# Grouped pass: the placement into slots behind the ranking of the following part, and VectorE's additions in turn with that part's marks

## The chip, the cores and the metric

The kernel runs on one core of one Trainium2 chip. The metric is the device time of one execution in microseconds (us); less is better. The kernel before was timed three times: 14748.55, 14740.11 and 14746.53 us.

## What is computed

Four graph layers over 12500 nodes with 64 features and 400000 edges, one behind the other, each as x = x + layer(relu(layernorm(x))):

```python
h = jnp.maximum(_layernorm(x, axis=-1), 0.0)
x = x + _L0_gnn_ref(h, edge_index, L0_gnn_w_i, L0_gnn_w_j)   # attention: softmax over each node's edges
x = x + _L1_gnn_ref(h, edge_index)                           # normalised sum over neighbours
x = x + _L2_gnn_ref(edge_index, h)                           # three rounds of such sums
x = x + _L3_gnn_ref(h, edge_attr_64, edge_weight, edge_weight_n2, Wq, Wk, Wv, src, dst)
```

Every layer sums over edges by node (`segment_sum`). The kernel does not sum edge by edge: it first sorts the edges into blocks of 128 nodes and then works with one-hot matrices and matrix products. The change lies in that sorting, the grouped pass.

## The kernel before

The stages of the program are: loading and preparing (to 625 us); **the grouped pass** (L1620 to L1695 on VectorE); the strips, which build the edge counts between blocks and the first layer from them; the second layer; the three rounds of the third; and the last layer, which reads the edges in their sorted order from the file `fileA`.

The grouped pass takes the edges in 416 parts (`NPP`) of 8 tiles (`PT`) of 128 edges, or 4 groups (`PG`) of two tiles. 104 iterations (`ITERS`) run over four parts each (`NPART`, the loop variable q); first and last iteration are written out, the others are a hardware loop (`turns`). For part n = 4 i + q:

- SyncE (`load_ends`, L670) loads the ends of the edges, `recB`, with four DMAs into one of four buffers, once the keys of part n - 4 are done (s_key). After each iteration it issues eight more loads for one part that GpSimd scatters into `fileA` (`load_scatter`).
- VectorE, `keys_by_tile` (L1625 to L1652): the names of the edges relative to the group's node (`names`, L1633), their low digits (`lodw`, L1637), the key (`key_v`, L1639), the one-hot keys of the part (`ohkey0`, L1644; this sets s_key), and then two **marks** (`marked`, L1650, r = 0 and 1): the one-hot keys times the digits. The marks wait for the part's own keys and for the placement of part n - 2 (s_placed), whose marks lie in the same buffer.
- TensorE, `rank_tiles` (L992): for each of four groups k the **ranking**, seven matrix products of the one-hot keys with triangular matrices, added up in PSUM bank k % 2 (`behind`, `across`, `ahead`; the products stand at L960). The group sets s_place.
- ScalarE, `read_ranks` (L1209): for each group two activations (L1219) that read the bank and sum it into `rank`; sets s_seen. TensorE may write the bank again only then. `rank` has two buffers, and the first group of part n waits for s_slot, the hot slots of part n - 2.
- VectorE, `slots_of` (L1654 to L1670): a cast of the ranks to positions (`posI`, L1659, s_posw, for GpSimd's scatters), `rank_up` (L1662), `rank_lo` (L1666), and the one-hot **hot slots** (`hot_slot`, L1669, s_slot).
- TensorE, `into_slots` (L978): the **placement**, 16 products (L987) of the hot slots with the marks into bank 6 or 7; sets s_placed. It stands in the middle of the ranking of the part behind it, after its group k = 1.
- VectorE, `keep_slots` (L1672 to L1682): loads four window numbers into registers (L1675), waits for the placement, and makes four **additions** (L1682) of the bank into the table `slots`. Each waits by s_kept for the one in front of it, since two may hit the same window.

VectorE's order in step n (`sort`, L1684) is: keys and marks of part n + 1, additions of part n - 1, cast and hot slots of part n:

```python
def sort(i):
    for q in range(NPART):
        if part_after(i, q, 1):
            keys_by_tile(*part_after(i, q, 1))
        if part_before(i, q, 1):
            keep_slots(*part_before(i, q, 1))
        slots_of(i, q)
```

No scheduler moves anything: each engine runs its instructions in the order written.

Of the kernel before, what the change touches and what calls it, by code (L numbers as in the profile page):

```python
# [20 lines left out]
ALU = mybir.AluOpType  # L21
# [11 lines left out]
def gnn_four_layers(nc, x, src, dst, edge_attr, edge_weight, edge_weight2, w_i, w_j, Wq, Wk, Wv, out):  # L33
# [4 lines left out]
    NBLK = -(-N // P)  # L38
# [6 lines left out]
    PT, PG = 8, 4  # L45
    NPART = 4
    SR = 4
    most = E // GROUP + NBLK
    ITERS = -(-most // (NPART * PG * 2 * SR)) * (2 * SR)
# [77 lines left out]
    with ExitStack() as ctx:  # L127
# [448 lines left out]
        def part_before(i, q, k):  # L576

            return (i, q - k) if q >= k else None if isfirst(i) else (i - 1, q - k + NPART)
# [334 lines left out]
        def _(pe):  # L913
# [78 lines left out]
            def rank_tiles(i):  # L992
                for q in range(NPART):
                    n = i * NPART + q
                    for k in range(PG):
                        r = k % 2
                        g = n * PG + k
                        if not (isfirst(i) and q == 0 and k < 2):
                            pe.wait_ge(s_seen, g - 1)
                            behind(r, q if k >= 2 else q - 1, k - 2)  # L1000
                        if k == 0:
                            if not (isfirst(i) and q == 0):
                                across(r, q - 1, PG - 1)
                            pe.wait_ge(s_key, n + 1)
                        else:
                            across(r, q, k - 1)
                        ahead(r, q, k)
                        if k == 1 and part_before(i, q, 1):
                            into_slots(*part_before(i, q, 1))

            turns(pe, ITERS, rank_tiles)
            into_slots(ITERS - 1, NPART - 1)
# [186 lines left out]
        def _(act):  # L1199
# [9 lines left out]
            def read_ranks(i):  # L1209
                for q in range(NPART):  # L1210
                    n = i * NPART + q
                    for k in range(PG):
                        act.wait_ge(s_place, n * PG + (k + 1))
                        if k == 0 and not (isfirst(i) and q < 2):
                            act.wait_ge(s_slot, n - 1)
                        if not (isfirst(i) and q == 0 and k < 2):
                            act.wait_ge(s_seen, n * PG + (k - 1))
                        for j in range(JT):
                            a = nc.scalar.activation(junk[:, k % 2 * JT + j, :], bank[k % 2][:, j * KB:j * KB + KB], ACT.Relu,  # L1219
                                                     bias=below[:, 0:1], accum_out=rank[:, q % 2, JT * k + j:JT * k + j + 1])  # L1220
                        a.then_inc(s_seen, 1)
# [116 lines left out]
        def _(v):  # L1338
# [283 lines left out]
            def by_group(of, width):  # L1622
                return of.rearrange("p (g t) -> p g t", t=JT).unsqueeze(2).broadcast_to((P, PG, width, JT))

            def keys_by_tile(i, q):  # L1625
# [16 lines left out]
                if not (first or second):  # L1642
                    v.wait_ge(s_place, n * PG - 2)
                nc.vector.tensor_tensor(ohkey0[:, q % 2, :, :, :], rep_key.unsqueeze(1).broadcast_to((P, PG, KB, JT)),  # L1644
                                        by_group(key_v[:, q % 2, :], KB), ALU.is_equal).then_inc(s_key, 1)
                v.wait_ge(s_key, n + 1)
                if not (first or second):
                    v.wait_ge(s_placed, n - 1)
                for r in range(2):
                    a = nc.vector.tensor_tensor(marked[:, q % 2, r, :, :, :], ohkey0[:, q % 2, :, 0:NBLK, :],  # L1650
                                                by_group(lodw[:, r, :], NBLK), ALU.mult)
                a.then_inc(s_bin, 1)  # L1652

            def slots_of(i, q):  # L1654

                n = i * NPART + q
                first = isinstance(n, int) and n == 0
                v.wait_ge(s_seen, n * PG + PG)
                nc.vector.tensor_copy(posI[:, bass.ds(n * PT, PT)], rank[:, q % 2, :]).then_inc(s_posw, 1)  # L1659
                if not first:  # L1660
                    v.wait_ge(s_up, n * 2)
                nc.vector.tensor_scalar(rank_up[:, :], rank[:, q % 2, :], -63.5, FLOOR128, ALU.add, ALU.add).then_inc(s_up, 1)  # L1662
# [6 lines left out]
                nc.vector.tensor_tensor(hot_slot[:, q % 2, :, :, :], rep_slot.unsqueeze(1).broadcast_to((P, PG, P, JT)),  # L1669
                                        by_group(rank_lo[:, :], P), ALU.is_equal).then_inc(s_slot, 1)  # L1670

            def keep_slots(i, q):  # L1672

                n = i * NPART + q
                v.load(wreg, blkW[0:1, bass.ds(i * (NPART * PG) + q * PG, PG)])  # L1675
                w = [v.snap(r, min_val=0, max_val=NW - 1) for r in wreg]
                v.wait_ge(s_placed, n + 1)
                for k in range(PG):
                    if not (isinstance(n, int) and n * PG + k == 0):
                        v.wait_ge(s_kept, n * PG + k)  # L1680
                    here = slots[:, bass.ds(w[k], 1), :].rearrange("p w a -> p (w a)")
                    nc.vector.tensor_tensor(here, here, bank[6 + q % 2][:, k * NBLK:k * NBLK + NBLK], ALU.add).then_inc(s_kept, 1)  # L1682

            def sort(i):  # L1684
                for q in range(NPART):
                    if part_after(i, q, 1):
                        keys_by_tile(*part_after(i, q, 1))
                    if part_before(i, q, 1):
                        keep_slots(*part_before(i, q, 1))
                    slots_of(i, q)  # L1690

            keys_by_tile(0, 0)
            turns(v, ITERS, sort, last=1)
            keep_slots(ITERS - 1, NPART - 1)
            v.wait_ge(s_kept, NPP * PG)  # L1695
            nc.vector.tensor_scalar(all_slots, all_slots, plain_f[:, 0:1], None, ALU.mult).then_inc(s_dve, 1)
            v.wait_ge(s_dve, nth())
# [445 lines left out]
```

## Time and profile before

| | us |
|---|---|
| median of three timed runs | 14746.53 |
| lowest, highest | 14740.11, 14748.55 |
| the profiled execution | 14785.84 |
| its span, first to last instruction | 14784.1 |
| busy: TensorE products / VectorE / GpSimd / ScalarE | 10870.6 / 8901.2 / 7950.2 / 4565.7 |

The trace is of the profiled execution; the 1.7 us between its time and its span lie around the program. Busy times are sums over the whole span, and the stages have different limits, so a change in one stage is read from that stage's part of the trace. In the trace PE is TensorE (PEld its weight loads), DVE VectorE, ACT ScalarE, POOL GpSimd and SP SyncE; a q behind the name means its queue, the instructions that compute nothing.

### The profile page before, as it was taken

The page shows a single profiled execution, that of the slowest core. Times are in us where ns is not written, and L with a number is a line of the kernel's source. Part 1 is how long each engine was busy: PE and PEld are TensorE (multiplying, and loading weights), DVE is VectorE, ACT ScalarE, POOL GpSimd, SP SyncE. Part 2 cuts the span into 40 slices and gives each one's busy share as a digit, 9 for nine tenths or more (in the row PEclk, how much of TensorE's full clock was granted, in tenths as well). Part 3 has the DMA queues.
Part 4 walks back from the last instruction along what each step waited for, and adds up shares of the span by engine and source line. Part 5 has one row for each costly group of instructions (what it writes and reads, how often), then busy time and mean ns, then how long its engine had stood idle before and what let it go on. Part 6 is the DMA issues. An engine that isn't in the chain of part 4 may idle for free.

```text
span 14784.1 us, 346590 instructions
## 1 busy us (share of the span) xinstructions
PE 10870.6 (74%) x110544; PEld 9587.7 (65%) x110545; DVE 8901.2 (60%) x17797; ACT 4565.7 (31%) x15049; POOL 7950.2 (54%) x7913
## 2 busy tenths in 40 slices
PE   5266666688888886799677676785777777777775
PEld 5255555566666665788655555664777777777775
DVE  9777777799999999899811111003444444444443
ACT  0155555555555554799600000001111111111111
POOL 0143434344444444688855555102777777777774
PEclk8699889999999998999899999996565555565555
DMA  9711111143434333211399999993222222222225
GB/s 354 95 31 31 31 31 31 32 141 136 138 137 138 137 133 119 47 32 32 81 386 387 371 387 377 392 406 112 76 76 75 76 76 76 76 76 76 76 76 53
DMA packets 2067650, 2072.94 MB, mean 140 GB/s; under 512 B 1358023, under 2 KB 1599305, under 8 KB 2057164
## 3 DMA queue, kind: packets, MB, share of 16 engines
q1 hardware_dynamic: 1494492, 759.83, 19.2%
q10 hardware_dynamic: 359536, 973.13, 17.2%
q0 software_dynamic: 212992, 332.69, 9.0%
q8 instruction: 258, 4.23, 0.1%
q14 instruction: 372, 3.05, 0.1%
HBM read 1453.81 MB, written 610.89 MB: 140 GB/s over the span
## 4 chain that ended last, share of the span: by engine, by line
DVE 21%; DMA 20%; issue 19%; PE 18%; POOL 13%; SPq 4%; DVEq 3%; ACT 2%; ACTq 1%; POOLq 0%
DMA area<-countfile 15%; POOL area L909 13%; DVE area L1742 5%; DVE area L1930 3%; PE bank L987 3%; PE bank L1175 2%; PE bank L1120 2%; DMA area<-fileA 2%; PE bank L1077 2%; PE bank L960 2%; PE bank L1158 2%; DMA area<-table,area 2%; ACT area L1219 2%; DVE area L1669 2%; DVE area L1726 2%
## 5 line engine op out<-in xcount | busy, mean ns | idle before, releaser
L790 POOL DMA_INDIRECT fileA<-area,posS x3328 | 4049.6, 1217 | 1279.1 <-issue 934.3
L909 POOL DMA_INDIRECT area<-table,area x3328 | 3380.1, 1016 | 1959.3 <-DMA area<-fileA 991.1
L1120 PE MATMUL bank<-area 128*128 128x128 f16 x28812 | 1969.6, 221 | 787.1 <-DMA area<-countfile 694.7
L1120 PEld LDWEIGHTS bank<-area 128*128 128x128 f16 x28812 | 1625.7, 98 | 1131.1 <-DMA area<-countfile 1058.3
L1175 PE MATMUL bank<-area 128*128 x6656 | 1526.5, 424 | 1111.8 <-DVE area L2087 1108.5
L1175 PEld LDWEIGHTS bank<-area 128*128 128x128 f32 x6656 | 1450.4, 330 | 1176.1 <-issue 1176.1
L1039 PE MATMUL bank<-area 128*128 128x261 f16 x9604 | 1959.7, 282 | 173.3 <-DVE area L1742 171.2
L784 POOL COPY posS<-area 128x8 int32 x416 | 148.3, 357 | 3480.3 <-DMA area<-fileB 3480.0
L1253 ACT ACTIVATE area<-bank 128x512 f16<-128x512 f32 (+1 forms) x2450 | 1441.7, 588 | 1221.2 <-PE bank L1023 1218.7
L1041 PE MATMUL bank<-area 128*128 128x131 f16 x9604 | 1811.2, 225 | 3.3 <-issue 3.1
L1742 DVE SCALAR_TENSOR_TENSOR area<-area,nsj 128x512 f16<-128x512 f32 (+1 forms) x2450 | 1665.2, 736 | 44.1 <-ACT area L1253 41.3
L1329 ACT COPY area<-bank 128x512 f32<-128x512 f32 x832 | 446.7, 589 | 4021.3 <-PE bank L1165 4021.3
L2076 DVE TENSOR_TENSOR area<-area 128x512 f32<-128x512 f32 x416 | 290.4, 698 | 2126.9 <-DMA area<-table,area 2126.9
L1998 DVE TENSOR_REDUCE total<-bank 128x64 f32<-128x128 f32 x294 | 71.9, 286 | 2339.1 <-PE bank L1120 2307.9
L1219 ACT ACTIVATE area<-bank,below 128x99 f32<-128x99 f32 x3328 | 1099.9, 341 | 1228.8 <-PE bank L960 1217.3
L1267 ACT CAST area<-bank 128x512 f16<-128x512 f32 (+1 forms) x2450 | 1198.7, 650 | 175.3 <-PE bank L1077 161.9
L1039 PEld LDWEIGHTS bank<-area 128*128 128x128 f16 x9604 | 951.0, 99 | 449.0 <-DVE area L1742 279.5
L1158 PEld LDWEIGHTS bank<-area 128*128 128x128 f32 x6656 | 1206.3, 279 | 4.2 <-DVE area L2087 4.2
L1158 PE MATMUL bank<-area 128*128 128x64 f32 x6656 | 1185.3, 356 | 4.0 <-DVE area L2087 4.0
L1023 PE MATMUL bank<-area 128*128 128x256 bf16 x4802 | 975.8, 283 | 268.6 <-DVE area L1726 229.1
L1077 PE MATMUL bank<-area 128*128 128x128 bf16 x9604 | 948.2, 219 | 197.5 <-DVE area L1930 192.4
L1041 PEld LDWEIGHTS bank<-area 128*128 128x128 f16 x9604 | 953.1, 99 | 44.4
(287 smaller groups left out, 17823.4 us busy)
## 6 DMA issues: line engine op xcount, KB each, us to landing
area<-countfile ACTq DMA_DIRECT2D x2058, 448.0 KB
countfile<-area SPq DMA_DIRECT2D x686, 448.0 KB
fileA<-area SPq DMA_DIRECT2D x64, 1742.0 KB, 40.8
area<-fileA SPq DMA_DIRECT2D x416, 268.0 KB
area<-in_edge_attr SPq DMA_DIRECT2D x1664, 64.0 KB
fileA<-area,posS POOLq DMA_INDIRECT x3328
area<-table,area POOLq DMA_INDIRECT x3328
recB<-fileB SPq DMA_DIRECT2D x1664, 7.0 KB
```

The lines of the kernel that those rows point to most:

```text
L790: pool.indirect_dma_start(fileA, bass.IndirectOffsetOnAxis(ap=posS[:, r, t:t + 1], axis=0), rowA[:, r, t, :], None).then_inc(s_scA[r], 16)
L909: pool.indirect_dma_start(gat[:, q, t, :], None, table[LAST], bass.IndirectOffsetOnAxis(ap=rec[:, q, t, A_IDX:A_IDX + 1].bitcast(I32), axi ...
L1039: nc.tensor.matmul(bank[2 * t + h][:, 0:HG], gbuf[:, u, t, cols], HP[:, a, 0:HG], start=(a == 0), stop=(a == NBLK - 1))
L1041: mm = nc.tensor.matmul(bank[4 + t][:, h * HC:h * HC + HC], cst[:, c % 2, t, u, cols], HP[:, a, 0:HC], start=False, stop=(a == NBLK - 1), ...
L1077: mm = nc.tensor.matmul(ct_bank(jj)[:, at:at + P], hotD[:, buf, w % WCH // 2, h * P:h * P + P, w % 2], hotS[:, buf, w % WCH // 2, :, w % 2 ...
L1120: mm = nc.tensor.matmul(bank[2 * par + h][:, 0:XW], cring[:, k % RINGC, j, h * P:h * P + P], X2[p % 2][:, a, :, :].rearrange("p k f -> p ( ...
L1158: mm = nc.tensor.matmul(bank[4 + q % 2][:, k * F:k * F + F], left[:, t, :], right[:, t, :], start=(t % JT == 0), stop=(t % JT == JT - 1))
L1175: mm = nc.tensor.matmul(bank[2][:, t * F:t * F + F], ohT[:, t, :], q_sb[:, bass.ds(blocks[t // JT], 1), :].rearrange("p b f -> p (b f)"), ...
L1219: a = nc.scalar.activation(junk[:, k % 2 * JT + j, :], bank[k % 2][:, j * KB:j * KB + KB], ACT.Relu, bias=below[:, 0:1], accum_out=rank[:, ...
L1253: nc.scalar.activation(cst[:, c % 2, 0:wins, u, :], bank[6 + a % 2][:, 0:wins * WIN].rearrange("p (t n) -> p t n", t=wins), ACT.Copy, accu ...
L1267: nc.scalar.copy(cts[:, jj % CTR, 0:2 * ws, :].rearrange("p t n -> p (t n)"), ct_bank(jj)[:, 0:ws * WIN]).then_inc(s_ct, 1)
L1742: nc.vector.scalar_tensor_tensor(gbuf[:, u, 0:wins, :], srow[:, par, 0:wins, :], nsj[:, a:a + 1], cst[:, c % 2, 0:wins, u, :], ALU.is_ge, ...
```

## The change

On TensorE the placement of part n - 1 moves from behind group 1 of the ranking of part n to behind group 3. On VectorE the marks are taken out of `keys_by_tile`; each of the first two additions is followed by one mark, the third by the cast to positions. `slots_of` moves in front of `keep_slots`, so that step n is: keys of n + 1, hot slots of n, additions of n - 1 with the marks of n + 1 and the cast of n between them. ScalarE's wait before it overwrites a rank buffer is now for the cast (s_posw), which has become the buffer's last reader.

```diff
--- before.py
+++ after.py
@@ -1005,8 +1005,8 @@
                         else:
                             across(r, q, k - 1)
                         ahead(r, q, k)
-                        if k == 1 and part_before(i, q, 1):
-                            into_slots(*part_before(i, q, 1))
+                    if part_before(i, q, 1):
+                        into_slots(*part_before(i, q, 1))
 
             turns(pe, ITERS, rank_tiles)
             into_slots(ITERS - 1, NPART - 1)
@@ -1212,7 +1212,7 @@
                     for k in range(PG):
                         act.wait_ge(s_place, n * PG + (k + 1))
                         if k == 0 and not (isfirst(i) and q < 2):
-                            act.wait_ge(s_slot, n - 1)
+                            act.wait_ge(s_posw, n - 1)
                         if not (isfirst(i) and q == 0 and k < 2):
                             act.wait_ge(s_seen, n * PG + (k - 1))
                         for j in range(JT):
@@ -1643,20 +1643,26 @@
                     v.wait_ge(s_place, n * PG - 2)
                 nc.vector.tensor_tensor(ohkey0[:, q % 2, :, :, :], rep_key.unsqueeze(1).broadcast_to((P, PG, KB, JT)),
                                         by_group(key_v[:, q % 2, :], KB), ALU.is_equal).then_inc(s_key, 1)
+
+            def wait_marks(i, q):
+
+                n = i * NPART + q
                 v.wait_ge(s_key, n + 1)
-                if not (first or second):
+                if not (isinstance(n, int) and n < 2):
                     v.wait_ge(s_placed, n - 1)
-                for r in range(2):
-                    a = nc.vector.tensor_tensor(marked[:, q % 2, r, :, :, :], ohkey0[:, q % 2, :, 0:NBLK, :],
-                                                by_group(lodw[:, r, :], NBLK), ALU.mult)
-                a.then_inc(s_bin, 1)
+
+            def mark(q, r):
+                return nc.vector.tensor_tensor(marked[:, q % 2, r, :, :, :], ohkey0[:, q % 2, :, 0:NBLK, :],
+                                               by_group(lodw[:, r, :], NBLK), ALU.mult)
+
+            def place(i, q):
+                nc.vector.tensor_copy(posI[:, bass.ds((i * NPART + q) * PT, PT)], rank[:, q % 2, :]).then_inc(s_posw, 1)
 
             def slots_of(i, q):
 
                 n = i * NPART + q
                 first = isinstance(n, int) and n == 0
                 v.wait_ge(s_seen, n * PG + PG)
-                nc.vector.tensor_copy(posI[:, bass.ds(n * PT, PT)], rank[:, q % 2, :]).then_inc(s_posw, 1)
                 if not first:
                     v.wait_ge(s_up, n * 2)
                 nc.vector.tensor_scalar(rank_up[:, :], rank[:, q % 2, :], -63.5, FLOOR128, ALU.add, ALU.add).then_inc(s_up, 1)
@@ -1669,7 +1675,7 @@
                 nc.vector.tensor_tensor(hot_slot[:, q % 2, :, :, :], rep_slot.unsqueeze(1).broadcast_to((P, PG, P, JT)),
                                         by_group(rank_lo[:, :], P), ALU.is_equal).then_inc(s_slot, 1)
 
-            def keep_slots(i, q):
+            def keep_slots(i, q, between):
 
                 n = i * NPART + q
                 v.load(wreg, blkW[0:1, bass.ds(i * (NPART * PG) + q * PG, PG)])
@@ -1680,18 +1686,37 @@
                         v.wait_ge(s_kept, n * PG + k)
                     here = slots[:, bass.ds(w[k], 1), :].rearrange("p w a -> p (w a)")
                     nc.vector.tensor_tensor(here, here, bank[6 + q % 2][:, k * NBLK:k * NBLK + NBLK], ALU.add).then_inc(s_kept, 1)
+                    between(k)
 
             def sort(i):
                 for q in range(NPART):
-                    if part_after(i, q, 1):
-                        keys_by_tile(*part_after(i, q, 1))
-                    if part_before(i, q, 1):
-                        keep_slots(*part_before(i, q, 1))
+                    new, old = part_after(i, q, 1), part_before(i, q, 1)
+                    if new:
+                        keys_by_tile(*new)
                     slots_of(i, q)
 
+                    def beside(k):
+                        if new and k < 2:
+                            if k == 0:
+                                wait_marks(*new)
+                            a = mark(new[1], k)
+                            if k == 1:
+                                a.then_inc(s_bin, 1)
+                        if k == 2:
+                            place(i, q)
+
+                    if old:
+                        keep_slots(*old, beside)
+                    else:
+                        for k in range(PG):
+                            beside(k)
+
             keys_by_tile(0, 0)
+            wait_marks(0, 0)
+            mark(0, 0)
+            mark(0, 1).then_inc(s_bin, 1)
             turns(v, ITERS, sort, last=1)
-            keep_slots(ITERS - 1, NPART - 1)
+            keep_slots(ITERS - 1, NPART - 1, lambda k: None)
             v.wait_ge(s_kept, NPP * PG)
             nc.vector.tensor_scalar(all_slots, all_slots, plain_f[:, 0:1], None, ALU.mult).then_inc(s_dve, 1)
             v.wait_ge(s_dve, nth())
```

VectorE, the loop's step in the grouped pass, before: two marks (L1650), the load of the window numbers (L1675, L1676), the four additions (L1682; the ISA rows are their waits), the cast (L1659):

```order
L1650 TENSOR_TENSOR area<-area,lodw 128x784 x2
L1675 TENSOR_LOAD area
L1676 ISA
L1682 ISA
L1682 TENSOR_TENSOR area<-area,bank 128x98
L1682 ISA
L1682 TENSOR_TENSOR area<-area,bank 128x98
L1682 ISA
L1682 TENSOR_TENSOR area<-area,bank 128x98
L1682 ISA
L1682 TENSOR_TENSOR area<-area,bank 128x98
L1659 CAST area<-rank 128x8
```

The same place in the changed kernel, with its line numbers (L1675 hot slots, L1681 the load, L1688 additions, L1655 marks, L1659 cast):

```order
L1675 TENSOR_TENSOR area<-area,rank_lo 128x1024
L1681 TENSOR_LOAD area
L1682 ISA
L1688 ISA
L1688 TENSOR_TENSOR area<-area,bank 128x98
L1655 TENSOR_TENSOR area<-area,lodw 128x784
L1688 ISA
L1688 TENSOR_TENSOR area<-area,bank 128x98
L1655 TENSOR_TENSOR area<-area,lodw 128x784
L1688 ISA
L1688 TENSOR_TENSOR area<-area,bank 128x98
L1659 CAST area<-rank 128x8
```

The hot slots now stand in front of the load, and between any two additions there is another instruction.

TensorE, one step of the loop, as a difference; L960 are the ranking's products, L981 and L983 the waits of the placement, L987 the placement. It leaves this place, between the last product of group 1 and the first of group 2:

```order
 L960 MATMUL bank<-area,before 128x198
-L981 ISA
-L983 ISA
-L987 MATMUL bank<-area 128x98 x16
 L999 REGISTER_ALU
 L960 MATMUL bank<-area,upto 128x198
```

and stands here, between group 3 and the first group of the following part:

```order
 L960 MATMUL bank<-area,before 128x198
+L981 ISA
+L983 ISA
+L987 MATMUL bank<-area 128x98 x16
 L999 ISA
 L960 MATMUL bank<-area,upto 128x198
```

The rows of the other engines read the same in both kernels but for ScalarE's semaphore.

## Rows read from the trace of the kernel before

**Rows 1.** Busy time by stretch: PE, PEld, DVE, ACT, POOL, granted clock, DMA share, GB/s

```profile
625.00:2960.00 2335.00, 1597.78 (x18296) 1352.65 (x18296) 1731.73 (x5825) 1193.15 (x6656) 931.50 (x1144) 0.90 0.18 32
10240.00:14784.00 4544.00, 3384.24 (x16783) 3302.31 (x16781) 2048.03 (x4207) 474.16 (x930) 3378.70 (x3327) 0.59 0.31 74
```

**Rows 2.** Timeline, VectorE, one part of the pass: start us, duration us, instruction

```profile
1537.61 0.26 DVE L1682 TENSOR_TENSOR area<-area,bank 128x98 f32 x1 [0.15 <-DVE area L1682]
1537.84 0.17 DVE L1659 CAST area<-rank 128x8 f32 x1
1537.95 0.17 DVE L1662 TENSOR_SCALAR rank_up<-rank 128x8 f32<-128x8 f32 x1
1538.16 0.17 DVE L1666 SCALAR_TENSOR_TENSOR rank_lo<-rank_up,rank 128x8 bf16<-128x8 f32 x1
1538.36 0.69 DVE L1669 TENSOR_TENSOR area<-area,rank_lo 128x1024 bf16<-128x1024 bf16 x1
1538.97 0.16 DVE L1633 TENSOR_TENSOR names<-recB,area 128x8 f32<-128x8 f32 x1
...
1539.52 0.57 DVE L1644 TENSOR_TENSOR area<-area,key_v 128x792 bf16<-128x792 bf16 x1
1540.22 1.04 DVE L1650 TENSOR_TENSOR area<-area,lodw 128x784 bf16<-128x784 bf16 x2
1541.72 0.26 DVE L1682 TENSOR_TENSOR area<-area,bank 128x98 f32 x1 [0.47 <-issue]
1542.14 0.26 DVE L1682 TENSOR_TENSOR area<-area,bank 128x98 f32 x1 [0.15 <-DVE area L1682]
...
1543.18 0.17 DVE L1659 CAST area<-rank 128x8 f32 x1
```

**Rows 3.** Who waited for whom, 625 to 2960 us: total us, times, longest

```profile
PE bank L987 <- DVE area L1669: 632.6, 415, 2.1
DVE area L1682 <- DVE area L1682: 192.5, 1238, 0.2
DVE area L1650 <- PE bank L987: 67.0, 121, 0.8
```

**Rows 4.** Groups of instructions, 625 to 2960 us: busy us, mean ns, idle before

```profile
L1650 DVE TENSOR_TENSOR area<-area,lodw 128x784 bf16<-128x784 bf16 x832 | 436.0, 565 | 96.0 <-PE bank L987 67.0 <-DVE area L1644 1.7
L1682 DVE TENSOR_TENSOR area<-area,bank 128x98 f32 x1664 | 428.0, 257 | 410.7 <-issue 215.5 <-DVE area L1682 192.5 <-PE bank L987 2.7
```

**Rows 5.** Lines 1675 and 1676, VectorE's queue: ns min/median/max, first and last start

```profile
L1675 DVEq TENSOR_LOAD <-area x416: 959/966/1207, 633.2 to 2955.7; - x139
L1676 DVEq FUSED_REGOPS  x416: 120/120/176, 634.4 to 2956.7; - x139
```

**Rows 6.** Timeline, placement on TensorE and first reads of groups on ScalarE, two stretches

```profile
1505.50 0.91 PE L987 MATMUL bank<-area 128*128 128x98 bf16 x16 [1.12 <-DVE area L1669]
1507.00 0.34 ACT L1219 ACTIVATE area<-bank,below 128x99 f32<-128x99 f32 x1 [1.83 <-PE bank L960]
...
1507.65 0.34 ACT L1219 ACTIVATE area<-bank,below 128x99 f32<-128x99 f32 x1
...
1508.65 0.34 ACT L1219 ACTIVATE area<-bank,below 128x99 f32<-128x99 f32 x1 [0.24 <-PE bank L960]
...
1533.30 1.45 PE L987 MATMUL bank<-area 128*128 128x98 bf16 x16 [1.88 <-DVE area L1669]
...
1535.78 0.34 ACT L1219 ACTIVATE area<-bank,below 128x99 f32<-128x99 f32 x1 [3.49 <-PE bank L960]
...
1536.77 0.34 ACT L1219 ACTIVATE area<-bank,below 128x99 f32<-128x99 f32 x1 [0.23 <-PE bank L960]
```

**Rows 7.** Busy time by stretch (columns of rows 1), two neighbouring stretches of 4 us

```profile
1528.00:1532.00 4.00, 3.12 (x42) 2.60 (x39) 2.91 (x9) 2.53 (x15) 3.08 (x4) 1.00 0.17 33
1532.00:1536.00 4.00, 2.70 (x27) 2.57 (x28) 3.06 (x9) 0.51 (x3) 1.71 (x2) 0.67 0.08 19
```

**Rows 8.** Waits of SyncE's own queue, 625 to 2960 us

```profile
SPq L676 <- DVE area L1644: 516.4, 192, 3.5
```

**Rows 9.** Line 665, SyncE's loads for scatters: ns min/median/max, first and last start

```profile
L665 SPq DMA_DIRECT2D area<-in_edge_attr x1664: 548/549/13371, 632.4 to 9299.2; - x185
```

## Prediction

> **What bounds the kernel now.** The change touches one stage, the grouped pass, so I first asked where that pass lies and which engine sets its pace. The busy time by stretch [rows 1] puts it between 625 and 2960 us: 2335 us for 416 parts, 5.61 us a part. No engine is full by its busy share (VectorE 1732 of 2335 us, TensorE 1598, ScalarE 1193), so a share does not name the bound; the order of VectorE's instructions does. In one part's timeline [rows 2] every VectorE row starts as soon as the one in front allows: cast at 1537.84, next cast at 1543.18, 5.34 us. The four additions (L1682, 257 ns each) stand 0.41 us apart, and two instructions that do not wait for each other stand closer: last addition to cast 0.23, hot slots to names 0.61 for an instruction of 0.69. The additions wait for VectorE's own semaphore s_kept. The waits say the same [rows 3]: in the pass VectorE waits for its own additions 192.5 us (1238 times), for the slot placement (L987) 67.0 us, and TensorE waits for VectorE's hot slots 632.6 us. So VectorE's program order is the bound and TensorE is mostly ahead of its work, but blocked: it is in order, and stands at the placement while the second half of a ranking is queued behind.
>
> The other 0.27 us of the mean 5.61 over the 5.34 of an undisturbed part are 67.0/416 = 0.16 of waits for the placement and 0.11 that I leave unexplained (loop ends, longer rows); the new order keeps that 0.11.
>
> **VectorE's new part, gap by gap.** Nothing is computed less; the same 14 instructions a part stand in another order, and the question is which start-to-start gaps change. From rows 2:
> - names to keys: 0.55, as before.
> - keys to rank_up: the marks waited for the keys' own semaphore (0.70). rank_up reads other data, made by ScalarE long before, and so needs no such wait. A 570 ns instruction followed by one without a wait: two marks (mean 565 ns [rows 4]) fill 1.04 us, so the second starts 0.475 behind the first. I take 0.48.
> - rank_up to rank_lo 0.21, rank_lo to hot slots 0.20, as before.
> - hot slots to the first addition: in between stands the load of four window numbers into registers. It takes 0.966 us and 0.120 for the arithmetic behind it [rows 5], 1.09 in all, and that fits the distance of second mark to first addition (1.50 - 0.475 = 1.03), so it starts with the instruction in front of it and not at its end. Behind the hot slots: 1.09.
> - addition to mark 0.23 (like addition to cast), mark to addition 0.48, both twice: 1.42. The own wait of an addition is over before the mark in front of it is.
> - third addition to cast 0.23, cast to fourth addition 0.41 - 0.23 = 0.18 (this one wait stays in part), fourth addition to the next names 0.23.
>
> The sum is 0.55 + 0.48 + 0.41 + 1.09 + 1.42 + 0.64 = 4.59 us against 5.34. With the 0.11: 4.70. What VectorE still waits for is priced from the other engines.
>
> **TensorE and ScalarE.** ScalarE reads pairs of tiles at 0.65 us a pair when a ranking's result is there, and 1.65 us from the pair of one bank to the next of that bank (1507.00 to 1508.65) [rows 6]. A part is at most two such turns and one placement (0.91): 4.21 us, and less, as the placement runs beside ScalarE's last pair. That is under 4.70, so at 2.4 GHz TensorE follows. The keys of part n+1 are ready 1.1 us into VectorE's step n, and their last rank about 0.5 + 1.65 + 2 x 0.65 = 3.5 us later; rank_up asks for it 4.70 us after that time, 1.2 us of slack. The additions want a placement that ends 3 us before them. The granted clock is not whole, though: 0.90 over the pass [rows 1], and single stretches of 4 us lie at 0.67 [rows 7], that is, partly at 1.2 GHz. There a pair of reads takes 0.99 us and the placement 1.45 [rows 6], a part 4 x 0.99 + 1.45 = 5.4 us. About one part in four or five meets such a stretch, is 0.7 us late and has 1.2 us of slack. Before, that cost 0.16 us a part, since the marks waited for a placement of the same step; now I take 0.03 (bounds 0 and the 0.16 of before).
>
> 4.73 us a part, then, against 5.61: 0.88 x 416 = **366 us less**.
>
> **What must keep up with it.** SyncE issues 24 loads for every four parts. It waits 516.4 us for the keys [rows 8], so it works (2335 - 516.4)/416 = 4.37 us a part. Below 4.73, so it is not the next bound, but it is a floor: no gain can exceed 1.24 x 416 = 516 us. GpSimd's scatters take one part in four of the pass and wait for their loads. The rest of them runs until their last load at 9299 us, 940 us before the last stage reads the file [rows 9, 1]; earlier by one amount, both keep their distance. The cast that GpSimd, and now ScalarE (s_posw), wait for comes about 0.5 us after the place it had in the step; GpSimd scatters it parts later, and ScalarE overwrites that rank buffer two parts on, so neither is held. The end of the pass has a hand-over: the last scatter starts with SyncE's loads, and pass and scatter end closer together. I allow 2 us.
>
> The sum goes against the profiled execution, 14785.8 us: 14785.8 - 366 + 2 = 14421.8. The median of the timed runs shown is 39.3 us below the profiled one, so the median becomes 14746.5 - 364 = **14382.5 us**.
>
> **A rule that speaks against this.** The trace shows an addition followed after 0.41 us by another and after 0.23 by the cast [rows 2]; the distance depends on the wait. The Trainium skill, VectorE: DVE Perf Modes, "The DRAIN you can't avoid", says that the next operation starts only when the pipe has emptied and that a semaphore between two operations costs nothing extra; it advises to save operations, not semaphores. The rows speak against it for these operations, and the same page says that an operation that is not held starts earlier.
>
> **The rivals.**
> 1. *Only waits for TensorE go.* Each VectorE instruction keeps its full distance whatever stands behind it: additions 0.41, marks their time. Then alternation saves nothing, and the 0.16 us of waits for the placement are all: 67 us, 14680. By the rule just quoted it would be this. Against it: 0.23 to the cast, and 0.475 from mark to mark. Chance 0.05.
> 2. *SyncE sets the pace.* If half of its 516 us of waits are not free time but latency between key and load, its work is 4.99 us a part: saves 258 us, 14488. For it: its margin is 0.36 us a part and small. Chance 0.07.
> 3. *TensorE slower.* If its clock sits at 1.2 GHz most of the pass, 5.4 us a part: saves 87 us, 14660. Against it: it will be busy for more of each us than now. Chance 0.05.
> 4. *Slower.* An addition reads PSUM, a mark SBUF. If each change from one to the other costs as much as an addition's wait for itself, full duration plus 0.15 us, the new order has more such changes than the old: addition to mark 0.41, mark to addition 0.72, both twice, the last three gaps 0.41 each, keys to rank_up 0.72, and a part is 0.55 + 0.72 + 0.41 + 1.09 + 2.26 + 1.23 = 6.26 if all pay, 5.7 if cast and names keep their 0.23 and 0.18. That is 5.67, with the 0.11 5.78: 0.17 x 416 = 71 us slower, 14817. It decides from 0.23 us a change on (the 0.91 between 5.61 and 4.70 over the four new changes between addition and mark). Against it: addition to cast, PSUM to SBUF, costs 0.23. Chance 0.03.
> 5. *The gain is there but is given back behind the pass*, where the strips meet later loads: nothing on the rows shows such a meeting; it would be within 0.2%. Chance 0.03.
>
> **How the numbers follow.** Forecast 0.77. It runs from 4.55 us a part (the load overlaps more, no waits, 441 us saved: 14306) to 4.95 (0.16 us of waits as before and 0.06 for the longer gaps of other parts: 275 saved, 14472). Rival 2 is just above; the range takes it in: 14300 to 14500, about 0.82 of the chance. A measurement of this kernel tells 0.2% from nothing, 29 us. Faster by more: the forecast and rivals 1 to 3, 0.94. Within it: 0.03. Slower: 0.03.
>
> **What would show it.** Right: the pass ends near 2595 us; VectorE's wait for its own additions drops from 1238 times to 416 at most; marks stand 0.23 behind an addition and additions 0.48 behind a mark; the wait for the placement nearly goes; TensorE's 632.6 us of waiting for the hot slots goes to waiting for the keys; the granted clock stays at 0.9 or above; SyncE's waits shrink to about 150 us. Wrong: additions 0.41 or more behind the mark's end (rivals 1, 4), VectorE waiting for recB (2), a clock near 0.5 in the pass (3), or a pass shorter by 366 and a span that is not (5).

## The result, and the profile after

| us | before | changed |
|---|---|---|
| median | 14747.12 (4 runs) | 14529.18 (4 runs) |
| lowest, highest | 14740.11, 14748.55 | 14524.05, 14530.2 |
| ratio | | 0.9852, 95% interval 0.9835 to 0.987 |

The changed kernel is faster by 218 us, 1.5%. The forecast was 364 us, with a range from 14300 to 14500 us. The direction holds, the size does not.

The busy time by stretch of the changed kernel, for the pass and for the last stage (columns as in [rows 1]):

```profile
608.00:2727.00 2119.00, 1496.64 (x18296) 1256.16 (x18296) 1612.28 (x5823) 1182.35 (x6656) 898.03 (x1144) 0.94 0.20 35
9980.00:14522.00 4542.00, 3395.48 (x16787) 3313.04 (x16787) 2056.75 (x4209) 474.12 (x930) 3366.09 (x3328) 0.59 0.30 74
```

The grouped pass takes 2119 us instead of 2335, which is 216 of the 218 us between the medians; the last stage holds the same work in the same time (GpSimd 3366 us busy, 3379 before). The granted clock of the pass rose from 0.90 to 0.94. The two profiled spans differ by 262 us, 44 more than the medians, since the profiled execution of before was 39 us above its median and that of the changed kernel 5 us below. Of the 44 us, 18 lie ahead of the pass, in work that the change does not touch (first names at 625.4 us before, 607.7 in the changed profile). In run 1, which has the same VectorE order as before, the pass begins at 608.4 and takes 2337 us, so the length of the pass before is not in doubt.

The waits, from 600 to 2750 us (total us, times, longest), against [rows 3]:

```profile
PE bank L960 <- DVE area L1644: 468.5, 366, 19.0
DVE area L1688 <- issue: 338.4, 416, 1.1
DVE names L1633 <- issue: 50.6, 102, 0.6
DVE area L1688 <- DVE area L1688: 0.8, 5, 0.2
```

and of SyncE's queue, against [rows 8]:

```profile
SPq L676 <- DVE area L1644: 304.2, 176, 2.6
```

VectorE's waits for its own additions are gone (192.5 us, 1238 times, to 0.8 us, 5 times), no row of VectorE waiting for the placement is left (67.0 before), and TensorE waits for the keys instead of the hot slots. SyncE's waits fell from 516 to 304 us. What stands out is VectorE's "issue" in front of an addition, which is idle time that the profile puts down to no other engine: 338.4 us, 416 times, 0.81 us in each part. In the kernel before it was 215.5 us [rows 4].

One part on VectorE's timeline, against [rows 2] (L1668 rank_up, L1672 rank_lo, L1675 hot slots, L1688 additions, L1655 marks, L1659 cast):

```profile
1500.43 0.17 DVE L1633 TENSOR_TENSOR names<-recB,area 128x8 f32<-128x8 f32 x1
...
1500.99 0.57 DVE L1644 TENSOR_TENSOR area<-area,key_v 128x792 bf16<-128x792 bf16 x1
1501.48 0.17 DVE L1668 TENSOR_SCALAR rank_up<-rank 128x8 f32<-128x8 f32 x1
1501.68 0.17 DVE L1672 SCALAR_TENSOR_TENSOR rank_lo<-rank_up,rank 128x8 bf16<-128x8 f32 x1
1501.88 0.69 DVE L1675 TENSOR_TENSOR area<-area,rank_lo 128x1024 bf16<-128x1024 bf16 x1
1503.35 0.26 DVE L1688 TENSOR_TENSOR area<-area,bank 128x98 f32 x1 [0.78 <-issue]
1503.55 0.57 DVE L1655 TENSOR_TENSOR area<-area,lodw 128x784 bf16<-128x784 bf16 x1
1504.04 0.25 DVE L1688 TENSOR_TENSOR area<-area,bank 128x98 f32 x1
1504.20 0.56 DVE L1655 TENSOR_TENSOR area<-area,lodw 128x784 bf16<-128x784 bf16 x1
1504.68 0.25 DVE L1688 TENSOR_TENSOR area<-area,bank 128x98 f32 x1
1504.85 0.17 DVE L1659 CAST area<-rank 128x8 f32 x1
1505.08 0.26 DVE L1688 TENSOR_TENSOR area<-area,bank 128x98 f32 x1
1505.84 0.17 DVE L1633 TENSOR_TENSOR names<-recB,area 128x8 f32<-128x8 f32 x1 [0.50 <-issue]
```

The gaps between additions and marks are as short as forecast or shorter: addition to mark 0.16 to 0.20, mark to addition 0.48 to 0.49. The hot slots, however, start at 1501.88 and the first addition at 1503.35, 1.47 us later, where the forecast had 1.09. VectorE is idle for 0.78 us of it. Over the whole pass this distance is 1.49 us by the median (1.36 to 1.62). The last line shows the second surprise: behind a loop's end the names start 0.76 us behind the addition, elsewhere 0.36 or less (1500.07 to 1500.43).

### The profile page after: what moved, and what is told of

The parts are those of the page before. It is cut to its first block, busy times and chain, and to the rows that moved or that the text cites. A ratio compares the mean times of both kernels' runs of the same rounds, so it can differ in the third digit from the quotient of the medians.

```text
span 14522.3 us, 346597 instructions
## 1 busy us (share of the span) xinstructions
PE 10774.1 (74%) x110544; PEld 9494.3 (65%) x110545; DVE 8787.3 (61%) x17797; ACT 4557.0 (31%) x15049; POOL 7895.7 (54%) x7913
## 3 DMA queue, kind: packets, MB, share of 16 engines
q14 instruction: 372, 3.05, 0.1%
## 4 chain that ended last, share of the span: by engine, by line
DVE 23%; DMA 21%; issue 20%; PE 14%; POOL 12%; DVEq 5%; SPq 3%; ACTq 1%; ACT 0%; POOLq 0%
DMA area<-countfile 15%; POOL area L909 12%; DVE area L1767 6%; DVE area L1955 3%; DVEq L1681 3%; PE bank L1175 3%; DMA area<-fileA 2%; DVE area L1688 2%; DMA area<-table,area 2%; PE bank L1158 2%; PE bank L1120 2%; PE bank L1077 2%; DVE area L1751 2%; SPq L608 2%; PE bank L1090 1%
## 5 line engine op out<-in xcount | busy, mean ns | idle before, releaser
L790 POOL DMA_INDIRECT fileA<-area,posS x3328 | 4017.2, 1207 | 1280.1 <-issue 934.6
L1120 PEld LDWEIGHTS bank<-area 128*128 128x128 f16 x28812 | 1624.4, 98 | 1120.4 <-DMA area<-countfile 1049.1
L1039 PEld LDWEIGHTS bank<-area 128*128 128x128 f16 x9604 | 950.5, 99 | 448.7 <-DVE area L1767 281.5
L960 PE MATMUL bank<-area,ones_b 128*128 128x99 bf16 x6652 | 835.5, 240 | 468.6 <-DVE area L1644 468.5
```

Source lines behind the costliest of these rows:

```text
L790: pool.indirect_dma_start(fileA, bass.IndirectOffsetOnAxis(ap=posS[:, r, t:t + 1], axis=0), rowA[:, r, t, :], None).then_inc(s_scA[r], 16)
L1039: nc.tensor.matmul(bank[2 * t + h][:, 0:HG], gbuf[:, u, t, cols], HP[:, a, 0:HG], start=(a == 0), stop=(a == NBLK - 1))
L1120: mm = nc.tensor.matmul(bank[2 * par + h][:, 0:XW], cring[:, k % RINGC, j, h * P:h * P + P], X2[p % 2][:, a, :, :].rearrange("p k f -> p ( ...
```

## Experiments

Two theories stood against each other. **L**: the load of the four window numbers into registers holds the first addition. It takes 0.97 us in VectorE's queue, nothing behind it is issued meanwhile, and the hot slots cover less of it than two marks did. **P**: the first addition waits for the placement, which now stands behind a whole ranking, and the profile puts that down to issue. All ratios are to the kernel before, run on the same chip.

### 1 and 2. Each half of the change alone

TensorE's half in the kernel before (VectorE's order untouched):

```diff
-                        if k == 1 and part_before(i, q, 1):
-                            into_slots(*part_before(i, q, 1))
+                    if part_before(i, q, 1):
+                        into_slots(*part_before(i, q, 1))
```

> TensorE's part of the change alone: the placement stands behind the whole ranking, VectorE keeps its old order. Theory L (the register load of the window numbers, 0.97 us, is what the forecast mis-sized) and theory P (the later placement holds the additions) both start from VectorE's order. L: VectorE's order bounds the pass as before, the marks go on waiting for the placement, whose start is set by the hot slots as before; within 25 us of the kernel before, 14725 to 14765. P: the placement comes later for VectorE, the marks wait more; slower than before by 50 us or more.

Measured: 14740.39 us, ratio 1.0001 (0.9991 to 1.001). The marks' wait for the placement is about what it was: 72.3 us over the whole pass against 67.0 before. The row is from a window that ends before the pass does:

```profile
DVE area L1650 <- PE bank L987: 68.0, 115, 1.0
```

So TensorE's move alone is worth nothing, as L says.

VectorE's half alone is the changed kernel with the same lines the other way round (placement back behind group 1).

> VectorE's part alone: new order of VectorE, placement still in the middle of the ranking (so it ends up to 1.5 us earlier than in the changed kernel). L: hot slots to first addition stays at 1.5 us, the pass at 5.1 us a part, 14530 within 25 us. P: that gap falls to about 1.1 us, 4.7 us a part, about 14380.

Measured: 14538.56 us, ratio 0.9866 (0.9849 to 0.9882), 9 us above the changed kernel; the two intervals overlap. The gap stays, hot slots to first addition on VectorE's timeline:

```profile
1503.64 0.69 DVE L1675 TENSOR_TENSOR area<-area,rank_lo 128x1024 bf16<-128x1024 bf16 x1
1505.12 0.26 DVE L1688 TENSOR_TENSOR area<-area,bank 128x98 f32 x1 [0.79 <-issue]
```

It is 1.48 us, with the placement at its old place. P falls. And the gain is that of VectorE's order: the pass takes 2134 us here and 2118 in the changed kernel, so TensorE's half adds at most some 16 us, which the intervals do not tell from noise.

### 3. Without the load

```diff
-                v.load(wreg, blkW[0:1, bass.ds(i * (NPART * PG) + q * PG, PG)])
-                w = [v.snap(r, min_val=0, max_val=NW - 1) for r in wreg]
+                w = range(PG)
```

The edit also leaves out the address arithmetic behind the load (0.12 us), and every part is added into the windows 0 to 3, so the table of slots is not the right one; only the time can be used.

> The changed kernel without the load of the window numbers: every part adds into the windows 0 to 3 (so the table of slots is not the right one). L: hot slots to first addition falls from 1.5 to 0.6 to 0.7 us, VectorE's part to 4.2 to 4.3 us; then SyncE's issue of loads (4.37 us a part before) becomes the bound; 14180 to 14260. P: only the 0.12 us of address arithmetic go, about 14480.

Measured: 14216.64 us, ratio 0.9645 (0.9629 to 0.9661). The first addition follows the hot slots without a gap (timeline):

```profile
1502.89 0.69 DVE L1675 TENSOR_TENSOR area<-area,rank_lo 128x1024 bf16<-128x1024 bf16 x1
1503.50 0.25 DVE L1687 TENSOR_TENSOR area<-area,bank 128x98 f32<-128x98 f32 x1
```

It is 0.61 us instead of 1.47. The other half of the expectation shows in the waits: VectorE now waits for the ends of the edges, and SyncE, which issues their loads, never waits:

```profile
DVE names L1633 <- DMA recB<-fileB: 107.0, 78, 3.9
```
```profile
SPq L676 <- DVE area L1644: 0.2, 1, 0.2
```

The pass (first names at 609.5, last addition at 2410.2 us) takes 4.33 us a part, close to the floor of 4.37 worked out ahead from SyncE's waits.

### 4. A mark in front of the load

(`...` stands for lines left out.)

```diff
+                between(-1)
                 v.load(wreg, blkW[0:1, bass.ds(i * (NPART * PG) + q * PG, PG)])
...
-                        if new and k < 2:
-                            if k == 0:
-                                wait_marks(*new)
-                            a = mark(new[1], k)
-                            if k == 1:
-                                a.then_inc(s_bin, 1)
-                        if k == 2:
+                        if new and k == -1:
+                            wait_marks(*new)
+                            mark(new[1], 0)
+                        if new and k == 0:
+                            mark(new[1], 1).then_inc(s_bin, 1)
+                        if k == 1:
                             place(i, q)
```

> The changed kernel with the first mark in front of the register load, the second mark between the first two additions, the cast between the second and third. L: the load starts beside the hot slots and runs beside hot slots and mark; the first addition stays 1.5 us behind the hot slots and a mark of 0.48 us plus 0.18 leaves the chain, the fourth addition waits for the third again (0.41): about 0.25 us a part less, 14530 - 100 = 14430. If instead the load starts only when the instruction in front of it is under way, first addition 1.47 us behind the start of the mark, 0.6 + 1.5 = 2.1 behind the hot slots: 0.35 us a part more, 14675.

Measured: 14502.56 us, ratio 0.984 (0.9824 to 0.9857): 27 us below the changed kernel, where 100 were expected. The kernel before was 10 us faster in this group of runs, so against it only 17 us are gained over the changed kernel, and the intervals of the two overlap; whether this order is better at all is not shown. The timeline and the load's own row (minimum, median and maximum ns, start):

```profile
1501.14 0.69 DVE L1675 TENSOR_TENSOR area<-area,rank_lo 128x1024 bf16<-128x1024 bf16 x1
1501.75 0.56 DVE L1655 TENSOR_TENSOR area<-area,lodw 128x784 bf16<-128x784 bf16 x1
1502.89 0.26 DVE L1689 TENSOR_TENSOR area<-area,bank 128x98 f32 x1 [0.58 <-issue]
```

```profile
L1682 DVEq TENSOR_LOAD <-area x1: 960/960/960, 1501.5 to 1501.5; - x1
```

The load starts at 1501.45, 0.31 us behind the hot slots and before the mark runs, so it does run ahead of the engine. But the mark's register arithmetic and waits stand in the queue in front of it, and the first addition comes 1.75 us behind the hot slots instead of 1.47 (by the medians of the pass, 1.66 instead of 1.49). The queue's own time, and not the engine's, is what binds from hot slots to addition.

That is how the load of [rows 5] has to be read. Its start in the kernel before, in the part of [rows 2], and in the changed kernel, in the part shown above:

```profile
L1675 DVEq TENSOR_LOAD <-area x1: 962/962/962, 1540.4 to 1540.4; - x1
```

```profile
L1681 DVEq TENSOR_LOAD <-area x1: 966/966/966, 1502.0 to 1502.0; - x1
```

In the kernel before it starts at 1540.4, behind the *first* mark (1540.22), with the second only queued; in the changed one at 1502.0, behind the hot slots (1501.88). In both the first addition comes 1.47 to 1.50 us behind the instruction beside which the load starts. The two parts are no exceptions: over the pass the load starts 0.16 us (median) behind the first mark in 414 of 416 parts before, and 0.11 us behind the hot slots in 413 parts of the changed kernel; from the load's start to the first addition it is 1.37 us in both. The chain of work in the changed kernel shows what that time holds (start us, us; DVEq is the queue):

```profile
1501.88 0.08 DVE area L1675
1501.99 0.97 DVEq L1681
1503.00 0.12 DVEq L1682
1503.23 0.07 DVEq L1688
1503.35 0.07 DVE area L1688
```

From the hot slots to the load it is 0.11 us. The load takes 0.97, 0.04 pass, the arithmetic takes 0.12, and another 0.23 us go by behind it, with the wait for the placement and the addition's own register step in them.

Why the load starts where it does can be read from the three orders, though no run tried it by itself. The hot slots wait for `rank_lo` and the first mark before the change for the keys, and the load starts only when they have started. The second mark waits for nothing new, nor has the mark of run 4 anything left to wait for, and the load starts before them. So the queue seems to stand still at an instruction whose semaphore is still to come, and to go past one whose semaphores are there.

### 5 and 6. Why the load takes 0.97 us

The same instruction with the same four registers is much shorter in the last stage of the kernel before (line 2053):

```profile
L2053 DVEq TENSOR_LOAD <-area x416: 339/344/365, 10262.9 to 14688.0; - x139
```

It is 0.344 us against 0.966. The two tables lie at different places: that one at byte 25088 of `area`, the window numbers at 58008, which is 8 bytes off a multiple of 16. (All bytes here and in the expectations count from the start of `area`, the one array that holds these tables. The program puts it at byte 33120 of each partition, a multiple of 32 but not of 64, so what is said of multiples of 16 and 32 holds for the partition too, and what is said of 64 does not.) The edit moves the window numbers and one other table, the first nodes of the groups (`node0`):

```diff
-        in_sort = run(HPL, SLOT0)
+        in_sort = run(-(-HPL // 16) * 16, SLOT0)
```

> The changed kernel with the tables of the sort moved by 10 columns (40 bytes), so that the window numbers start at byte 58048 of each partition (a multiple of 64) and not at 58008. Nothing else changes. The same load of four registers takes VectorE 0.344 us in the last stage, from a table at byte 25088, and 0.966 us here. Theory A (the place of the table makes the load long): 0.35 us also here, hot slots to first addition 0.85 instead of 1.50, a part 4.45 us, 14529 - 260 = 14270, a little more if SyncE's 4.37 us a part begins to hold it. Theory B (the load is long because VectorE is busy beside it): stays 0.96 us, 14530.

Measured: 14319.46 us, ratio 0.9714 (0.9698 to 0.9731); 210 us faster than the changed kernel. Theory A holds and theory B falls. The load's row, the timeline around it, and the pass:

```profile
L1681 DVEq TENSOR_LOAD <-area x416: 340/347/592, 617.6 to 2509.8; - x139
```

```profile
1502.35 0.69 DVE L1675 TENSOR_TENSOR area<-area,rank_lo 128x1024 bf16<-128x1024 bf16 x1
1503.19 0.26 DVE L1688 TENSOR_TENSOR area<-area,bank 128x98 f32 x1 [0.16 <-issue]
...
1507.13 0.69 DVE L1675 TENSOR_TENSOR area<-area,rank_lo 128x1024 bf16<-128x1024 bf16 x1
1508.09 0.26 DVE L1688 TENSOR_TENSOR area<-area,bank 128x98 f32 x1 [0.27 <-issue]
```

```profile
610.00:2514.00 1904.00, 1410.55 (x18293) 1178.93 (x18291) 1643.64 (x5820) 1172.37 (x6656) 1028.89 (x1144) 1.00 0.22 39
```

The load takes 0.347 us, hot slots to first addition 0.84 to 0.96 us, and the pass 4.58 us a part (first names at 608.3, last addition at 2511.8). The time is 50 us above the expected 14270. SyncE's floor is not the reason: VectorE waits for the ends of the edges 1.1 us in all, and SyncE still waits for the keys 95.7 us. Hot slots to first addition is 0.90 us in the mean where 0.85 was expected, 19 us in all. Another 31 us are in `rank_up` (L1668), which takes 101.3 us in all, 243 ns in the mean, against 70.2 us and 169 ns in the changed kernel: 152 of its 416 take over 0.3 us here, and 6 in the changed kernel. All 152 stand beside a scatter of GpSimd (L790), but so do 134 of the other 264. What makes them longer was not tried. TensorE's granted clock is 1.00 in the pass, against 0.94; no run shows by itself what raised it.

The same move in the kernel before:

> The same move of the tables by 10 columns in the kernel before. Theory A: the load falls to 0.35 us, and the chain from the marks to the first addition is then bound by the marks themselves: 1.50 becomes about 1.10 us; 0.4 us a part less, less what the waits for the placement take back; 14737 - 150 = 14590 (14560 to 14640). Theory B: 14737.

Measured: 14468.58 us, ratio 0.9811 (0.9795 to 0.9828). That is 121 us below the expected 14590 and outside its range. Two things came together:

```profile
1503.93 1.08 DVE L1650 TENSOR_TENSOR area<-area,lodw 128x784 bf16<-128x784 bf16 x2
1504.93 0.24 DVE L1682 TENSOR_TENSOR area<-area,bank 128x98 f32 x1
```

```profile
610.00:2663.00 2053.00, 1429.87 (x18296) 1214.84 (x18296) 1706.85 (x5826) 1175.04 (x6656) 955.03 (x1144) 0.99 0.20 36
```

First mark to first addition fell from 1.50 to 1.00 us, not much more than the time of the two marks, where 1.10 was expected. And the marks wait for the placement 7.9 us in all, 67.0 before; the clock rose from 0.90 to 0.99. So the change alone, on aligned tables, is worth 14468.6 - 14319.5 = 149 us, and the 40 bytes alone 278 us, more than the 218 of the change.

### 7 and 8. The loop's end

VectorE's loop of the pass, two iterations written out in each turn:

```diff
-            turns(v, ITERS, sort, last=1)
+            def two_sorts(j):
+                sort(j * 2 + 1)
+                sort(j * 2 + 2)
+
+            sort(0)
+            with v.Fori(0, (ITERS - 2) // 2) as j:
+                two_sorts(j)
+            sort(ITERS - 1)
```

> The changed kernel with VectorE's loop of the grouped pass written out for two iterations, so half as many loop ends. In the changed kernel the names behind a loop end start 0.76 us behind the last addition, elsewhere 0.30. Theory E (the loop end, which stood behind the 0.69 us of the hot slots and now stands behind a 0.26 us addition, shows): 51 x 0.46 = 23 us less, 14506. If longer code costs as much: 14530 or more.

Measured: 14668.19 us, ratio 0.9947 (0.993 to 0.9963), 139 us slower than the changed kernel. Theory E missed the sign; that longer code costs was the alternative, and it costs far more than was thought. Names behind a loop end, hot slots (L1675) once in each turn, and the instruction queue's DMA traffic from 1000 to 2000 us (packets, MB), here and in the changed kernel:

```profile
DVE names L1633 <- issue: 155.4, 51, 3.4
DVE area L1675 <- DVE rank_lo L1672: 37.6, 50, 0.9
```

```profile
q14 instruction: 174, 1.43, 0.5%
```

```profile
q14 instruction: 61, 0.50, 0.2%
```

There are half as many loop ends, but each costs 3.05 us (155.4/51) instead of 0.50 (50.6/102), 105 us more in all. A second pause once in each turn, in front of the hot slots, has 37.6 us more. Nearly three times as many packets of instructions are fetched, and in this trace they keep step with the loop: a packet of that queue starts 1.8 to 3.2 us ahead of the branch at the loop's end in all 51 turns, and one within 1.5 us behind it in 50; in the changed kernel that is 0 and 25 of 102. So the longer body seems to be fetched anew in each turn. The packets do not tell which engine they are for, and no other length of the body was tried. Together with the aligned tables:

> Both edits, the table's place and two iterations a loop. If A and E hold and SyncE does not bind, 4.45 - 0.06 us a part, 14250; with SyncE's 4.37 us a part as a floor, and VectorE waiting for the ends of the edges now and then, no gain over the aligned kernel, 14270.

Measured: 14440.53 us, ratio 0.9793 (0.9777 to 0.9809): 121 us slower than aligned alone, about the same loss; both expected times (14250 and 14270) were missed for the same reason.

### 9 and 10. Which multiple counts

The changed kernel again, the tables moved by 4 and by 6 columns (`run(HPL + 4, SLOT0)` and `run(HPL + 6, SLOT0)`).

> The changed kernel with the tables moved by 4 columns (16 bytes): the window numbers start at byte 58024, as before 8 bytes off a multiple of 16. Theory A16 (what counts is whether the four registers' 16 bytes start at a multiple of 16): the load stays at 0.96 us, the time at 14529. If any move helps (a conflict with a neighbour), 14320.

Measured: 14529.89 us, ratio 0.9855 (0.9827 to 0.9884); the load's row:

```profile
L1681 DVEq TENSOR_LOAD <-area x416: 959/965/1210, 623.8 to 2728.7; - x139
```

> Moved by 6 columns (24 bytes): byte 58032, a multiple of 16, not of 32. A16: the load takes 0.35 us, 14320 within 20. If a multiple of 32 or 64 is what counts, 0.96 us in at least half of the loads (the parts' numbers lie 16 bytes apart), 14420 to 14530.

Measured: 14312.44 us, ratio 0.9708 (0.968 to 0.9736):

```profile
L1681 DVEq TENSOR_LOAD <-area x416: 340/348/586, 619.7 to 2511.9; - x139
```

At byte 58024 (8 off a multiple of 16) the load takes 0.965 us, at byte 58032 (a multiple of 16 but not of 32) 0.348 us. So it is not that any move helps, as it would with a conflict with a neighbour, and no multiple above 16 is needed. Addresses 4 or 12 bytes off were not tried. This is, with run 5, the fastest version that loads the window numbers.

## Why the prediction was wrong, point by point

**The bound** was right: VectorE's order set the pace. Run 1 (TensorE's half, no gain) and run 2 (VectorE's half, the gain) show it.

**Gaps that shrink** were right: the additions' waits for themselves went, and marks and additions alternate at 0.16 to 0.20 and 0.48 us. From first addition to third it is 1.33 us (1503.35 to 1504.68) for a forecast 1.42.

**The step that failed is the term for the load**, "Behind the hot slots: 1.09". It measured 1.47 us in the part shown and 1.51 in the mean of the pass: 0.42 us a part, 173 us, more than the whole shortfall of 150 (the pass gained 216 us instead of 366). The prediction took load and arithmetic, 1.09 us of queue time, found that this fitted the distance from the *second* mark to the first addition (1.03), and put the load's start there. That fit was a coincidence. The load's own start, which is in the trace, lies behind the *first* mark, and the distance that moves with it is the whole 1.50: besides the 1.09 there are the 0.11 to 0.16 us before the load starts and the 0.27 around the arithmetic, which the term left out. Two marks of 1.04 us covered this queue time before; the hot slots cover 0.69. So the order that took 0.45 us of waiting out between the additions put 0.3 us of uncovered queue time in front of them (0.47 us idle before, 0.78 now). Run 3 takes the load out and the gap with it, run 5 shortens the load alone (by 0.62 us) and the gap by as much (0.61 in the mean), and run 2 excludes the placement.

**The other terms nearly cancel.** From first to third addition the mean is 1.32 us a part for a forecast 1.42, 0.10 less. The fourth addition to the next names is 0.40 us in the mean where 0.23, with the 0.11 for what was unexplained and the 0.03 for the placement, makes 0.37. The loop's end is in it: it stood behind the hot slots, which hid most of it, and now stands behind a 0.26 us addition, 0.50 us idle, 102 times, 51 us. The remaining gaps differ by 0.01 us in all: 0.42 - 0.10 + 0.03 + 0.01 = 0.36 us, which is 5.09 measured less 4.73 forecast.

**TensorE and the clock**: right in that VectorE's waits for the placement went and none came in their place. **Rival 3**, a slower clock, did not happen: it went up, from 0.90 to 0.94.

**SyncE's floor** of 4.37 us a part was about right (4.33 in run 3), and it is no bound at 5.09 (304 us of waits left). Rival 2 did not happen.

**Rival 1**, in which every instruction keeps its full distance (14680), did not happen: addition to mark is 0.16 to 0.20 us where addition to addition was 0.41. The Trainium skill, VectorE: DVE Perf Modes, "The DRAIN you can't avoid", says that a semaphore between two operations costs nothing extra; for these short operations the trace disagrees, with the two numbers just given. **Rival 4** is excluded by the same rows: changing between PSUM and SBUF costs nothing that shows. **Rival 5** did not happen: 218 us between the medians, 216 in the pass. So none of the rivals came; the measured time lies between those of rivals 2 and 3, for a reason that was not among them. A slip in the range: its upper end, 4.95 us a part, counts the 0.03 us of waits twice (4.70 + 0.16 + 0.06 is 4.92), which makes 12 us.

## What to carry to other kernels

An engine's instruction queue has a time of its own, beside the engine's. Before moving a register load, find where it *starts* in the trace, not only how long it takes: what runs beside it covers it, and whatever takes that place has to be as long. Count the queue's steps up to the instruction that needs the registers, not the load alone, and do not take a start from a distance that happens to fit. And when one instruction takes three times as long in one place as in another, ask what differs before hiding it: here the place of a table, 8 bytes off a multiple of 16, was worth more in the kernel before (278 us) than the reordering (218).

## What was not expected of the hardware

A load of four registers from SBUF by VectorE takes 0.344 to 0.348 us from an address that is a multiple of 16 bytes (25088, 58032, 58048) and 0.965 to 0.966 us from one that is 8 bytes off (58008, 58024), whether hot slots or marks run beside it. On SyncE the same kind of load, from byte 148224, takes 0.301 us in the changed kernel. The Trainium skill, Advanced Engine Details and Errata, "SBUF Cachelines", gives SBUF lines of 16 bytes and a penalty for accesses that each go to another line. It does not speak of register loads; the rows agree in so far as a load across two such lines is the slow one. Why it is nearly three times as long and not twice stays open.

A loop body about twice as long on VectorE, with the other engines' unchanged, turned 0.50 us at each loop's end into 3.05 us (run 7).
